# Two head groups of a delta-rule recurrence as two interleaved chains on VectorE, and an addition of x on GpSimd

### What does this kernel compute?

```python
xn = layernorm(x)
# first layer: recurrence and feed-forward, both from xn
static = xn @ W.T
k = rmsnorm(xn by head); v = -static; beta = -(eta * (1 - lam) / 8)
for t in range(512):                     # S: 8 x 8 for each sequence and head
    S = S * lam
    err = v[t] - k[t] @ S
    S = S + beta * outer(k[t], err)
    o[t] = k[t] @ S
x = x + layernorm(static + o) * w + b + ffn(xn)
# ffn: w3(gelu(h2(gelu(h1(silu(w1 xn) * (w2 xn))))))
# second layer: linear attention with decay, and a linear map
xn = layernorm(x)
x = x + attention(xn) + linear(xn)
```

### What does the change do?

VectorE's five operations of a block become ten, each on one group (64 values of state for each partition instead of 128). The two groups are worked alternately, the second half a block behind the first, so that an instruction seldom follows the one that it depends on. Counts of the semaphores are adapted. The four products with the identity (128x128 each, for a slot) leave TensorE; GpSimd adds x to the copied result in SBUF with one 128x512 addition for a slot, and the store waits for that.

```diff
-                    dve.tensor_tensor(pg[q][:, at, :, :, 0:DH].rearrange("p (v g) i k -> p v g i k", g=G),
-                                      by_head(state[q]), of_tokens(tok_p[u], t), ALU.mult).then_inc(m1_ok, 1)
...
+        def products1(g, blk):
...
+            dve.wait_ge(s_ok, states_before(g, blk))
+            dve.tensor_tensor(pg[q][:, at, :, :, 0:DH].rearrange("p (v g) i k -> p v g i k", g=G)[:, :, g, :, :],
+                              of_group(g, state[q]).rearrange("p (v k) -> p v k", k=DH).unsqueeze(2).to_broadcast([P, DH, BLK, DH]),
+                              tok_p[u][:, g, b * BLK:b * BLK + BLK, :].unsqueeze(1).to_broadcast([P, DH, BLK, DH]),
+                              ALU.mult).then_inc(m1_ok, 1)
...
+        def sums1(g, blk):
+            u, b, at, q = place(blk)
+            dve.wait_ge(m1_ok, G * blk + g + 1)
+            if at == 0 and g == 0:
+                dve.wait_ge(r_laid, blk // PH + 1)
+            dve.tensor_reduce(w_here(g, blk), pg[q][:, at, :, :, :].rearrange("p (v g) i k -> p v g i k", g=G)[:, :, g, :, :],
+                              AX.X, ALU.add).then_inc(w_ok, 1)
...
+        for blk in range(blocks + 1):
+            if blk < blocks:
+                products1(0, blk)
+            if blk > 0:
+                sums2(1, blk - 1)
+            if blk < blocks:
+                sums1(0, blk)
+            if blk > 0:
+                update(1, blk - 1)
+            if blk < blocks:
+                products2(0, blk)
+                products1(1, blk)
+                sums2(0, blk)
+                sums1(1, blk)
+                update(0, blk)
+                products2(1, blk)
...
+        def add_x(q):
+            pool.wait_ge(y_ok, q.count(1, 3))
+            pool.wait_ge(xt_in, q.count(16, 16))
+            pool.tensor_tensor(y_t[:, :, :], y_t[:, :, :], x_t[:, :, :], ALU.add).then_inc(yx_ok, 1)
...
+            if n >= 2:
+                add_x(Slot(n - 2))
             for o in range(NB):
                 hidden_rest(Slot(n), o)
...
-            pe.wait_ge(xt_in, q.count(16, 16))
...
-                nc.tensor.matmul(y_at[:, tokens], c.ident[:, :], x_t[:, t, :], start=False, stop=False)
```

More of the change, by code:

```diff
@@ L208, in prepare @@
         ws_tr, ws_ok, exps, decays_ok = sem("ws_tr"), sem("ws_ok"), sem("exps"), sem("decays_ok")
-        ones_in, chain_ok, factors_ok = sem("ones_in"), sem("chain_ok"), sem("factors_ok")
+        ones_in, factors_ok = sem("ones_in"), sem("factors_ok")
         tr_done, hi_done, lo_done, w3_done = sem("tr"), sem("hi"), sem("lo"), sem("w3")
@@ L419, in _ @@
                                    base=DH - 1, pattern=[[DH, H], [0, DH]], channel_multiplier=-1).then_inc(const_done, 1)
-                links = [0]
+                links = [5]
                 def link(ins):
                     links[0] += 1
-                    ins.then_inc(chain_ok, 1)
-                    pool.wait_ge(chain_ok, links[0])
+                    ins.then_inc(pool_chain, 1)
+                    pool.wait_ge(pool_chain, links[0])
                 def head_factors():
@@ L888, in recur_and_second_layer, with place, states_before, states_after @@
     state = [r[:, VG * TPH:VG * TPH + VG * DH] for r in rec]
+    VK = DH * DH
+    def place(blk):
+        b = blk % BSEG
+        return (blk // BSEG) % 2, b, b % PH, (b // PH) % 2
+    def states_before(g, blk):
+        return G * blk + g if blk > 0 else 1
+    def states_after(blk):
+        return G * blk + 1
     ffn = ExitStack()
@@ L924, in recur_and_second_layer @@
     hh_ok, hl_ok = sem("f_hh_ok"), sem("f_hl_ok")
-    e_ok, y_ok, y_out = sem("f_e_ok"), sem("f_y_ok"), sem("f_y_out")
+    e_ok, y_ok, yx_ok, y_out = sem("f_e_ok"), sem("f_y_ok"), sem("f_yx_ok"), sem("f_y_out")
     HW = DH * DH * H // 2
@@ L1053, in load_after @@
         def load_after(seg, u):
-            sp.wait_ge(s_ok, seg * BSEG + (BSEG + 1))
+            sp.wait_ge(s_ok, states_after(seg * BSEG + BSEG))
             load(seg + 2, u)
@@ L1072, in store_y @@
         def store_y(q, more=True):
-            sp.wait_ge(y_ok, q.count(1, 3))
+            sp.wait_ge(yx_ok, q.count(1, 1))
             if more:
@@ L1205, in vector @@
     def vector(dve):
[L1206 to L1213, removed]
-        dve.memset(state[0], 0.0).then_inc(s_ok, 1)
[L1216 to L1232, removed]
-                    dve.tensor_tensor(pg[q][:, at, :, :, 0:DH].rearrange("p (v g) i k -> p v g i k", g=G),
-                                      by_head(state[q]), of_tokens(tok_p[u], t), ALU.mult).then_inc(m1_ok, 1)
[L1236 to L1253, removed]
@@ new lines, in of_group @@
+        def of_group(g, ap):
+            return ap[:, g * VK:g * VK + VK]
+        def products1(g, blk):
+            u, b, at, q = place(blk)
+            if b == 0:
+                if blk > 0:
+                    dve.wait_ge(laid, blk // BSEG + 1)
+                elif g == 1:
+                    dve.wait_ge(p_begun, 1)
+            if blk == 1:
+                dve.wait_ge(laid, 1)
+            dve.wait_ge(s_ok, states_before(g, blk))
[3 more added lines that the diff above has]
+                              ALU.mult).then_inc(m1_ok, 1)
@@ new lines, in w_here @@
+        def w_here(g, blk):
+            u, b, at, q = place(blk)
+            return w_of[q].rearrange("p (v g) t -> p v g t", g=G)[:, :, g, at * BLK:at * BLK + BLK]
+        def sums1(g, blk):
+            u, b, at, q = place(blk)
+            dve.wait_ge(m1_ok, G * blk + g + 1)
[3 more added lines that the diff above has]
+                              AX.X, ALU.add).then_inc(w_ok, 1)
@@ new lines, in products2, with sums2 @@
+        def products2(g, blk):
+            u, b, at, q = place(blk)
+            dve.wait_ge(w_ok, G * blk + g + 1)
+            dve.tensor_tensor(of_group(g, kw).rearrange("p (v k) i -> p v k i", k=DH),
+                              w_here(g, blk).unsqueeze(2).to_broadcast([P, DH, DH, BLK]),
+                              blk_k[u][:, g, b, :, :].unsqueeze(1).to_broadcast([P, DH, DH, BLK]), ALU.mult).then_inc(m2_ok, 1)
+        def sums2(g, blk):
+            dve.wait_ge(m2_ok, G * blk + g + 1)
+            dve.tensor_reduce(of_group(g, gain), of_group(g, kw), AX.X, ALU.add).then_inc(gain_ok, 1)
@@ new lines, in update @@
+        def update(g, blk):
+            u, b, at, q = place(blk)
+            after = ((b + 1) // PH) % 2
+            dve.wait_ge(gain_ok, G * blk + g + 1)
+            if at == PH - 1 and g == 0:
+                dve.wait_ge(w_saved, blk // PH + 1)
+            dve.scalar_tensor_tensor(out=of_group(g, state[after]), in0=of_group(g, state[q]), scalar=c.lam4[:, :],
+                                     in1=of_group(g, gain), op0=ALU.mult, op1=ALU.add).then_inc(s_ok, 1)
+        dve.memset(state[0], 0.0).then_inc(s_ok, 1)
@@ new lines, in vector @@
+        blocks = NSEG * BSEG
+        for blk in range(blocks + 1):
[5 more added lines that the diff above has]
+                sums1(0, blk)
+            if blk > 0:
+                update(1, blk - 1)
[6 more added lines that the diff above has]
+                products2(1, blk)
@@ L1630, in gpsimd @@
         gates(last)
+        add_x(last.back(2))
         hidden_rest(last, 0)
@@ L1640, in gpsimd @@
         residual(0)
+        add_x(last.back(1))
         inverse2(0)
@@ L1645, in gpsimd @@
         outputs(2)
+        add_x(last)
         outer(0, 0)
@@ L1819, in lay_r @@
             if phase >= 2:
-                act.wait_ge(w_ok, PH * (phase - 1))
+                act.wait_ge(w_ok, G * PH * (phase - 1))
             act.activation(pg[q][:, :, :, :, DH].rearrange("p a vg i -> p vg a i"),
@@ L1830, in save_w @@
                 act.wait_ge(w_out[u], 16 * G * (seg // 2 + 1))
-            act.wait_ge(s_ok, PH * (phase + 1) + 1)
+            act.wait_ge(s_ok, states_after(PH * (phase + 1)))
             act.activation(seg_w[u][:, :, :, at * TPH:at * TPH + TPH].rearrange("p v g t -> p (v g) t"),
```

### What does the profiler show before the change?

How to read it: one execution, slowest core, us unless ns; L and a number is a source line. 1 busy time by engine, 2 the same in 40 slices (tenths; PEclk the granted TensorE clock), 3 DMA queues, 4 the chain that set the end, 5 groups by cost and what they waited for, 6 DMA issues and landing times.

```text
span 825.7 us, 12664 instructions
## 1 busy us (share of the span) xinstructions
PE 747.5 (91%) x3453; PEld 531.0 (64%) x3453; DVE 740.5 (90%) x1396; ACT 593.8 (72%) x1363; POOL 624.6 (76%) x624
## 2 busy tenths in 40 slices
PE   4879888598999999999999999987689999999998
PEld 2444443476778888778887778864346666666665
DVE  5989899899999999999999999999678889899887
ACT  7878776688877887877887877878466556766731
POOL 3767789796866886769687569667779778989883
PEclk9999999899999999999999999999799999999999
DMA  6678655500514205134160160320432221211001
GB/s 161 202 242 255 210 206 181 143 14 22 133 38 101 78 24 116 38 86 93 38 140 1 38 140 26 102 85 13 132 102 93 62 65 52 78 52 39 0 27 39
DMA packets 136069, 75.71 MB, mean 92 GB/s; under 512 B 74827, under 2 KB 118861, under 8 KB 136013
## 3 DMA queue, kind: packets, MB, share of 16 engines
q1 hardware_dynamic: 134956, 74.58, 32.5%
q10 hardware_dynamic: 1056, 0.52, 0.2%
HBM read 39.86 MB, written 33.55 MB: 89 GB/s over the span
## 4 chain that ended last, share of the span: by engine, by line
DVE 52%; PE 24%; issue 3%; POOL 1%; ACT 1%; DVEq 0%; POOLq 0%; ACTq 0%; SPq 0%
DVE r_rec L1239 12%; DVE r_kw L1242 11%; DVE r_gain L1247 11%; DVE r_pg L1233 11%; PE f_ps L2360 7%; PE f_ps L2361 6%; DVE r_rec L1252 6%; PE f_ps L2337 4%; PE r_rec L2395 1%; PE r_rec L2389 1%; PE r_rec L2379 1%; PE f_ps L2368 1%; DVE l_qs L1287 1%; PE f_ps L2328 1%; PE r_rec L2377 1%
## 5 line engine op out<-in xcount | busy, mean ns | idle before, releaser
L1607 POOL TENSOR_TENSOR l_kv<-l_qkv 128x1024 f32<-128x1024 f32 x64 | 124.7, 1953 | 24.3 <-PE f_ps L2361 22.5
L1484 POOL TENSOR_TENSOR f_hl<-f_h,f_hh 128x512 fp32r<-128x512 f32 x64 | 82.5, 1302 | 63.6 <-ACT f_hh L1867 63.5
L2222 PE MATMUL f_ps<-f_hh,w_hi 128*128 128x512 f32 x256 | 101.2, 395 | 0.4 <-ACT f_b L1856 0.4
L1239 DVE TENSOR_REDUCE r_rec<-r_pg 128x64 f32<-128x576 f32 x128 | 97.4, 761 | 4.6 <-ACT r_pg L1821 0.3
L2222 PE MATMUL f_ps<-f_gh,w_hi 128*128 128x512 f32 x256 | 99.9, 390 | 1.3 <-POOL f_gl L1484 1.2
L1287 DVE TENSOR_TENSOR l_qs<-f_ps,l_qd 128x1024 f32<-128x1024 f32 x64 | 78.1, 1221 | 25.2 <-PE f_ps L2361 18.7
L1492 POOL TENSOR_TENSOR f_g<-f_a,f_b 128x512 f32<-128x512 f32 x64 | 81.8, 1288 | 24.3 <-ACT f_b L1856 24.1
L1247 DVE TENSOR_REDUCE r_gain<-r_kw 128x128 f32<-128x512 f32 x128 | 87.8, 686 | 4.4
L1484 POOL TENSOR_TENSOR f_gl<-f_g,f_gh 128x512 fp32r<-128x512 f32 x64 | 82.2, 1296 | 6.4 <-ACT f_gh L1862 6.4
L1294 DVE TENSOR_REDUCE l_o_in<-l_qs 128x128 f32<-128x1024 f32 x64 | 77.2, 1211 | 0.5
L2360 PE MATMUL f_ps<-l_kv,tri 128*128 128x512 f32 x128 | 70.0, 630 | 6.2 <-DVE l_qs L1287 5.2
(11 more groups left out here) (228 smaller groups left out, 2094.3 us busy)
## 6 DMA issues: line engine op xcount, KB each, us to landing
scratch_xnT<-p_xnT SPq DMA_DIRECT2D x16, 256.0 KB, 2.1
scratch_K<-p_kout SPq DMA_DIRECT2D x16, 256.0 KB, 2.4
scratch_fac<-p_fac SPq DMA_DIRECT2D x16, 256.0 KB, 2.0
scratch_R<-p_rr SPq DMA_DIRECT2D x16, 256.0 KB, 3.0
scratch_P<-p_pp SPq DMA_DIRECT2D x16, 256.0 KB, 2.3
first_x<-scratch_xnT SPq DMA_DIRECT2D x16, 256.0 KB, 2.8
first_xt<-in_L_attn_x_dram SPq DMA_DIRECT2D x16, 256.0 KB, 3.0
scratch_W<-r_w SPq DMA_DIRECT2D x16, 256.0 KB, 4.1
```

The lines of the kernel that those rows point to most:

```text
L1239: dve.tensor_reduce(w, pg[q][:, at, :, :, :], AX.X, ALU.add).then_inc(w_ok, 1)
L1484: pool.tensor_tensor(lower, full, upper.bitcast(F32), ALU.subtract).then_inc(done, 1)
L1607: pool.tensor_tensor(dst, k, v, ALU.mult).then_inc(kv_ok, 1)
L2222: nc.tensor.matmul(bank, c.w_hi[:, weights[k], :], upper[k], start=k == 0, stop=False)
```

### How fast was the old version?

| what | before |
|---|---|
| measured times, median of 3 | 825.81 us (822.2 to 828.02) |
| span of the profiled execution | 825.7 us |
| busy over the span: PE, DVE, ACT, POOL | 747.5, 740.5, 593.8, 624.6 us |
| busy in 200 to 300 us: PE, DVE, ACT, POOL | 95.7, 94.7, 80.5, 75.9 us |
| busy in 560 to 600 us: PE, DVE, ACT, POOL | 29.4, 30.9, 25.2, 29.8 us |
| granted TensorE clock, 200 to 400 us | 1.00 of full |
| one feed-forward slot (second-layer products begin at 229.28 and 254.22 us) | 24.94 us |
| chain that ended last: VectorE, TensorE | 52%, 24% of the span |
| `f_hl` on GpSimd (128x512): one; idle ahead of all 64 | 1302 ns; 63.6 us |
| last copy but two of the recurrence (`save_w(29)`) begins | 563.00 us |

### What was predicted before the run?

VectorE's recurrence and TensorE's slots, tied through ScalarE's copies, were taken to bound the kernel; the recurrence ending 15 to 19 us earlier, less a few us in the second layer, gave 825.8 - 15 = 811 us, between 801 and 826.

### Did it help?

Faster: a run takes 1.5% less time than it did.

Timed beside each other, the changed kernel took 813.22 us (median of 4 runs, 811.62 to 819.06) and the kernel before 824.02 us. The ratio is 0.9848, with a 95% interval of 0.9813 to 0.9883: the change makes the kernel faster by 1.2 to 1.9%. The span of the profiled execution after is 811.7 us, against 825.7 us before.

What follows compares the result with a forecast made beforehand.

Steps and rivals of the forecast that it cites:

- VectorE's step: In the recurrence, 256 columns whose successor does not need them cost 0.34 us; a block takes 3.12 us, 0.24 less.
- Which stream takes over: At the recurrence, at most two phases ahead of ScalarE's copies: not all 31 us saved arrive, TensorE's slots take over.
- The slots: On TensorE, eight passes of the identity leave each slot: 0.89 us less a slot, 14 us over 16 slots.
- GpSimd's addition, and the last phase: GpSimd's addition, about 1.3 us, fits idle time ahead of `f_hl`; the last phase, 12.5 us, follows the copy at 563.00.
- The sum: Whole kernel: recurrence ends 15 to 19 us earlier, second layer keeps some 244 us; 825.8 - 15 = 811 us.

### Why was the prediction right in its time, and where a step of it missed?

The main cause of the outcome: two coupled streams stood at the limit together, and the change shortened both. With the recurrence's split alone the kernel's time was 0.998 of before (0.9953 to 1.0008), with the addition of x moved to GpSimd alone 1.0002 (0.9979 to 1.0025), and with both 0.9848 (0.9813 to 0.9883). Neither half measured as a gain; the gain of about 1.5% belongs to the pair. The traces show how. Before, VectorE worked the recurrence without a wait and ended it 416.8 us after ScalarE's first copy of its results. With TensorE's slots shortened alone it still ended after 416.7 us. With VectorE made faster alone it ended after 410.6 us, as it then waited for copies whose places TensorE's slots set. With both it ended after 400.9 us.

- **VectorE's step.** The prediction took the cost of an instruction whose successor doesn't need it from the preparation stage (0.34 us for 256 columns) and summed a block of 3.12 us. It is 3.08 us, with 0.33 us a step. That the overlap of independent neighbours does it is shown by the run in which the same ten instructions stood in dependent order: 4.12 us a block and 926.37 us for the kernel (one run). The Trainium skill, "VectorE: DVE Perf Modes", section "The DRAIN you can't avoid", says that a next instruction does not start until the pipe is empty, and its rules for kernel authors advise fewer operations rather than fewer semaphores. By that rule twice the operations would have cost time; here they took less, and the measurement decides. The same section adds that a next instruction that is not held starts earlier; the trace agrees for neighbours whose semaphore waits were already met, by 0.07 us.
- **Which stream takes over.** The prediction said that the 31 us which VectorE could save would not all arrive, as the recurrence may run only two phases ahead of ScalarE's copies, and TensorE's slots place those. The trace agrees: VectorE waits 19.2 us for the copies after the change, and 28.8 us where only the split was made.
- **The slots.** Predicted: 0.89 us a slot over 16 slots, 14 us. The output part of a slot did shrink from 4.38 to 3.49 us. But only 14 slots of the feed-forward hold an output part; the last two outputs follow behind. Between the run with the split alone and the whole change, twelve whole slots differ by 0.97 us each, and the ends of the slots, counted from the first copy, by 372.0 - 358.5 = 13.5 us. The sum held; its factors were a little off. Against the kernel before, the slots end 16.7 us earlier, some 1.6 us of which are an accident of that profile: one of its slots, with a granted clock of 0.94 from 438 to 465 us, took 26.6 us, where those beside it took 24.1 or 25.0.
- **GpSimd's addition, and the last phase: the steps that failed.** The prediction let the addition fit into idle time and let the recurrence end one phase, 12.5 us, after the copy that stood at 563.00 us. Fifteen of the sixteen additions did fit: GpSimd's idle time ahead of `f_hl` (the rest of the feed-forward's last hidden values) shrank from 63.6 to 33.1 us, and TensorE's waits for ScalarE's `f_a` stayed at 14.9 us. The last did not: GpSimd waited 2.55 us for the last result and then added for 1.27 us, ahead of the first outer product of the second layer. TensorE, ScalarE and then ScalarE's last copy but one stood behind it. That copy, at 563.80 us, let the recurrence end, not the length of the last phase. The copy that the prediction counted from came 16.7 us earlier than before the change, at 546.30 us instead of 563.00, but 17.5 us passed from it to the last copy but one, where 12.2 us had passed before, and 19.3 us to the end of the recurrence, where 18.2 us had passed. With the split alone, without an addition on GpSimd, the outer product and the last copy but one came 3.8 us sooner after the end of the slots than in the whole change. With the last addition placed behind that outer product the copy came 2.2 us sooner, and VectorE's last wait fell from 5.09 to 2.94 us. A second delay was TensorE's clock. In the kernel before, the two pairs of 128x384 products ahead of this copy took 0.91 and 0.88 us, at a granted clock of 1.00 of full (2.4 GHz). With the split alone they took 1.65 and 1.62 us at 0.50 (1.2 GHz), and the copy stood 36.8 us behind the end of the slots instead of 35.3. In the whole change the clock was 0.50 there too, from 561.5 to 566 us, and the second pair took 1.62 us.
- **The sum.** A recurrence that ends 15 to 19 us earlier was forecast, and it ended 581.19 - 565.59 = 15.6 us earlier. The second layer, forecast to keep its 244 us or so and to give back a few, took 246.1 us instead of 244.5. The spans differ by 14.0 us and the medians of the times by 10.8 us, where 15 us was forecast. That 811 us came so near to 813.22 is in part luck: the larger saving of the slots in that profile and the late last copy, neither of them forecast, nearly cancelled.

### What carries over to other kernels?

Where two engines run coupled streams and both are nearly always busy (here 95.7 and 94.7 us of 100), price a change of each stream against the other's limit: each half alone may measure as nothing, and only the pair pays. A chain of small dependent VectorE instructions gains from being cut in two interleaved chains when two independent halves cost less than one dependent whole (here 2 x 0.33 = 0.66 us for twice 256 columns, against 0.73 us for 512); read both from rows of neighbours that do and don't depend on each other. Work that is moved to a less busy engine still stands in that engine's order: look at its last instance, where the next stage's first work queues behind it.

### What did the runs show of the hardware that was not expected?

VectorE starts an instruction whose waits are met before the one ahead of it has ended: 64 columns with a scalar operand lasted 0.27 us and cost 0.20 us from start to start, 256 columns 0.40 and 0.33 us, 288 columns 0.44 and 0.36 us. In dependent order 256 columns cost 0.45 us, some 0.12 us more, and 512 columns 0.73 us, so about 1.1 ns a column. If that holds for independent ones too, 256 columns leave an estimated 0.05 us of fixed cost. The Trainium skill, "Vector Engine (DVE) Microarchitecture Reference", section "Measured stream behaviour on trn2", gives 1.0417 ns a column and about 75 ns an instruction after queue overlap. The estimate by that page is 0.342 us for 256 columns; the trace has 0.33 us.
